# Layer norm folded into weights, a router per four batches, and expert slots planned in two halves

## The chip, the cores and the metric

The kernel runs on one core of a Trainium2 chip. The metric is the device time of the whole program in microseconds (us), the median of repeated executions. Five engines work in order, each on its own queue of instructions, and wait for one another by semaphores: PE (TensorE: matmuls, with their weight loads), DVE (VectorE), ACT (ScalarE), POOL (GpSimd) and SP (SyncE, which here only issues transfers).

## The reference, cut to what matters

`x` has 32 batches of 256 nodes with 256 features. A graph layer comes first, and then a mixture of 8 experts of which each token takes 2.

```python
x = x + gnn(_layernorm(x), adj, Wq, Wk, Wv)
x = x + ffn(_layernorm(x), Wg, bg, W1, W3, W2)

# gnn, for each batch
q, k, v = n @ Wq.T, n @ Wk.T, n @ Wv.T
rel = adj.T * (q @ k.T)
out = (rel / norm(rel, axis=-1, keepdims=True)) @ v

# ffn, over all 8192 tokens
logits = xt @ Wg + bg                    # 8 experts
top_vals, top_idx = top_k(logits, 2);  gates = softmax(top_vals)
y = sum over the two chosen experts of gate * ((silu(xt @ w1) * (xt @ w3)) @ w2)
```

## The kernel before, in words

Everything is written out by hand: each engine has its own program, and the order of the code is the order of the queue. Matmuls in full precision are made of three faster ones: an operand is split into a high part (ACT, a cast, names `_hi`) and a low part (DVE, a subtraction, names `_lo`), and `product` (L1037) multiplies hi by hi, lo by hi and hi by lo.

**Graph layer.** A step `k` of `graph_steps` works on several batches at once, each at another stage. Steps 9 to 28 are a hardware loop that takes four steps a turn; the others are written out. On PE a step does, in order: `g` = A·xn (A is Wq·Wk, made once), `v` = xn·Wv, the transposes of the second layer norm's result `xn2` (L1086), five small matmuls that count ranks for the router (L1096 to L1100), `rel` (xn·g), the transposes of the first layer norm's result `xn` (L1117), the router's logits (L1127, full precision), `mix` = rel·v (L1137, full precision, each matmul two rows of the trace) and `norm`, a column sum of rel squared (L1146). ACT normalizes twice (`xn`, L718, and `xn2`, L738) and casts; DVE makes the statistics, the low parts, the residual `x1` (L858) and, for each batch, the router: the two largest logits and their places (`max`, `max_index`), the chosen experts, the rank of each token in its expert's list, and a row number `row_u`. POOL computes three powers a step (L571, L578, L599) and writes four sets of 128 table entries a step by indirect transfers (`table<-entry,row_u`, L561): token number and gate weight, into one of four tables. In each step one piece of W1 and W3 is split as well (L684, L945).

**Between.** When all 32 batches are routed, DVE plans the 135 slots: a slot is 128 tokens of one expert, padded. POOL fetches each slot's rows of the four tables (`by_slot`, L609), PE turns them (L1158), DVE makes `ids` of them, and POOL gathers the first slots' tokens (`xg<-tokens,gather_id`, L630). W2 is loaded and split here (`split_down`, L675, and `lo_of_down`, L795).

**Experts.** For slot `s` PE does: the transposes of `h` of slot s−1 (L1199), `up1` and `up3` (twelve matmuls of 512 columns, L1037), the transposes of the next slot's tokens (L1184), and `down` of slot s−1 (twelve of 256 columns). ACT casts, applies silu (L767) and scales the result `y` by the gate (L774); POOL copies the slot's ids (L627, L639), gathers the slot after next and adds `y` to `out` by an indirect transfer (L644), each of which waits for the one before it to land.

## Time and profile before

| | us |
|---|---|
| three runs | 1017.45, 1021.79, 1022.70 |
| median | 1021.79 |
| span of the profiled execution, from first to last instruction | 1015.1 |
| graph layer, to the start of its last `mix` | 287.75 |
| from there to the first `y` | 63.1 |
| from the first `y` to the last instruction | 664.2 |

The span leaves out what lies before the first and after the last instruction; the profiled execution has no time of its own on the page, and the three runs lie 2.4 to 7.6 us above its span. PE is busy for 94% of the span. A busy PE still may wait between two instructions, since a matmul's row lasts until its result is written while the next one has begun; what a stretch costs is read from the starts.

### The profile page before, as it was taken

How to read it: one execution, taken by the hardware profiler on the slowest of the kernel's cores; microseconds unless marked ns; L12 is line 12 of the kernel's file. 1: busy time of each engine (PE TensorE's matmuls, PEld its weight loads, DVE VectorE, ACT ScalarE, POOL GpSimd, SP SyncE). 2: the span in 40 equal slices, each digit the busy share in tenths (PEclk: the TensorE clock that was granted, in tenths of full speed). 3: DMA queues.
4: the chain of work that ended last, by engine and by line, in shares of the span. 5: the costliest groups of instructions: out<-in, count | busy, mean ns of one | idle time of the engine just before them, and what ended most of it. 6: DMA issues, size and time to landing. Idle time of an engine off the chain costs nothing.

```text
span 1015.1 us, 23772 instructions
## 1 busy us (share of the span) xinstructions
PE 951.1 (94%) x6302; PEld 857.3 (84%) x6303; DVE 503.2 (50%) x1660; ACT 451.4 (44%) x939; POOL 633.1 (62%) x853
## 2 busy tenths in 40 slices
PE   6999999999961799999999999999999999999995
PEld 5999899999951688888888888888888888888884
DVE  4788889898874333333333333333333333333331
ACT  3666666666642243433443333433334433433432
POOL 2277777778766466666566665666566666656663
PEclk9999999999975799999999999999999999999998
DMA  9833233323244133333333333333333333333332
GB/s 323 268 107 95 84 93 94 91 87 93 84 129 111 26 54 57 52 53 55 55 53 52 52 56 51 52 57 52 52 57 54 54 52 56 52 52 54 54 52 32
DMA packets 67419, 77.64 MB, mean 76 GB/s; under 512 B 11076, under 2 KB 58336, under 8 KB 67392
## 3 DMA queue, kind: packets, MB, share of 16 engines
q0 software_dynamic: 30336, 36.10, 22.0%
q1 hardware_dynamic: 37056, 41.21, 13.1%
q8 instruction: 13, 0.21, 0.1%
q14 instruction: 14, 0.11, 0.1%
HBM read 40.28 MB, written 37.00 MB: 76 GB/s over the span
## 4 chain that ended last, share of the span: by engine, by line
DMA 37%; PE 26%; issue 18%; POOL 10%; ACT 4%; DVE 2%; POOLq 2%; SPq 0%; DVEq 0%; ACTq 0%
DMA out<-y,scatter_id 31%; PE bank L1037 18%; ACT y L774 4%; DMA table<-entry,row_u 4%; POOL table L561 3%; PE bank L1137 3%; POOL xg L630 2%; POOL out L644 2%; PE bank L1199 1%; POOL gather_id L627 1%; DMA x_in<-in_x 1%; DMA xg<-tokens,gather_id 1%; PE bank L1127 1%; PE bank L1146 1%; POOL rstd L599 1%
## 5 line engine op out<-in xcount | busy, mean ns | idle before, releaser
L644 POOL DMA_INDIRECT out<-y,scatter_id x135 | 215.6, 1597 | 148.5 <-ACT y L774 118.1
L1037 PE MATMUL bank<-up_hi,xgt_hi 128*128 x540 | 223.6, 414 | 1.0 <-DVE xgt_lo L1011 1.0
L1037 PE MATMUL bank<-up_hi,xgt_lo 128*128 x540 | 213.4, 395 | 0.0
L1037 PE MATMUL bank<-up_lo,xgt_hi 128*128 x540 | 212.7, 394 | 0.0
L1019 DVE TENSOR_TENSOR ht_lo<-bank,ht_hi 128x512 fp32r<-128x512 f32 x135 | 93.4, 692 | 240.4 <-ACT ht_hi L762 240.4
L630 POOL DMA_INDIRECT xg<-tokens,gather_id x135 | 134.9, 999 | 116.1 <-POOL gather_id L627 109.9
L1023 DVE TENSOR_TENSOR h<-bank,h 128x512 f32<-128x512 f32 x135 | 93.4, 691 | 187.0 <-PE bank L1037 187.0
L1037 PE MATMUL bank<-w_hi,ht_hi 128*128 x540 | 163.8, 303 | 3.3 <-issue 1.8
L561 POOL DMA_INDIRECT table<-entry,row_u x128 | 140.1, 1095 | 41.5 <-issue 36.3
L1037 PE MATMUL bank<-w_hi,ht_lo 128*128 x540 | 152.7, 283 | 0.0
L1037 PE MATMUL bank<-w_lo,ht_hi 128*128 x540 | 152.5, 282 | 0.0
L774 ACT ACTIVATE y<-bank,gates 128x256 f32<-128x256 f32 x135 | 64.1, 475 | 171.0 <-DMA out<-y,scatter_id 150.8
L767 ACT ACTIVATE h<-bank 128x512 f32<-128x512 f32 x135 | 80.7, 598 | 97.7 <-PE bank L1037 97.7
L1037 PEld LDWEIGHTS bank<-up_hi,xgt_lo 128*128 128x128 f32 x540 | 102.2, 189 | 22.2
L1037 PEld LDWEIGHTS bank<-up_hi,xgt_hi 128*128 128x128 f32 x540 | 102.6, 190 | 18.7 <-issue 1.4
L1037 PEld LDWEIGHTS bank<-up_lo,xgt_hi 128*128 128x128 f32 x540 | 102.9, 190 | 17.9
L753 ACT CAST xgt_hi<-bank 128x256 fp32r<-128x256 f32 x135 | 50.5, 374 | 141.6 <-PE bank L1184 141.6
L1037 PEld LDWEIGHTS bank<-w_hi,ht_hi 128*128 128x128 f32 x540 | 103.0, 191 | 5.0 <-issue 4.9
L627 POOL COPY gather_id<-ids 128x1 uint32 (+1 forms) x135 | 99.9, 740 | 6.5 <-DVE ids L1001 6.5
L1037 PEld LDWEIGHTS bank<-w_lo,ht_hi 128*128 128x128 f32 x540 | 103.6, 192 | 0.0
L1037 PEld LDWEIGHTS bank<-w_hi,ht_lo 128*128 128x128 f32 x540 | 103.1, 191 | 0.0
L1199 PE MATMUL bank<-ident,h 128*128 128x128 f32 x540 | 81.1, 273 | 0.0
(142 smaller groups left out, 1829.8 us busy)
## 6 DMA issues: line engine op xcount, KB each, us to landing
x_in<-in_x SPq DMA_DIRECT2D x32, 256.0 KB, 3.4
up_raw<-in_w SPq DMA_DIRECT2D x16, 512.0 KB, 7.0
out<-x SPq DMA_DIRECT2D x32, 256.0 KB, 2.2
tokens<-xn SPq DMA_DIRECT2D x32, 256.0 KB, 4.2
w_raw<-in_w SPq DMA_DIRECT2D x8, 512.0 KB, 6.1
xg<-tokens,gather_id POOLq DMA_INDIRECT x135, 2.8
out<-y,scatter_id POOLq DMA_INDIRECT x135, 3.8
table<-blank SPq DMA_DIRECT2D x4, 520.0 KB, 6.5
```

Source lines behind the costliest of these rows:

```text
L561: pool.indirect_dma_start(tables[j][:, :], bass.IndirectOffsetOnAxis(row_u[:, q, j:j + 1], 0), entry[:, q, kk, t, :], None).then_inc(entri ...
L627: pool.tensor_copy(gather_id[:, q:q + 1], ids[:, bass.ds(s.value(), 1)]).then_inc(gid_ready, 1)
L630: pool.indirect_dma_start(xg[:, q, :], None, tokens_dram[:, :], bass.IndirectOffsetOnAxis(gather_id[:, q:q + 1], 0)) \
L644: pool.indirect_dma_start(out[:, :], bass.IndirectOffsetOnAxis(scatter_id[:, q:q + 1], 0), y[:, q, :], None, compute_op=ALU.add).then_inc( ...
L753: act.copy(xgt_hi[:, :, :], xgt_ps).then_inc(xgthi_ready, 1)
L767: act.activation(h[:, :], up1_ps[:, :], ACT.Silu).then_inc(silu_ready, 1)
L774: act.activation(y[:, d.place(2), :], down_ps, ACT.Copy, scale=gates[:, bass.ds(d.value(), 1)]).then_inc(y_ready, 1)
L1019: dve.tensor_tensor(ht_lo[:, :, :], ht_ps, ht_hi[:, :, :], ALU.subtract).then_inc(htlo_ready, 1)
L1023: dve.tensor_tensor(h[:, :], up3_ps[:, :], h[:, :], ALU.mult).then_inc(h_ready, 1)
L1037: mm = pe.matmul(out_ps, left[a], right[b], start=(first and i == 0), stop=(last and i == 2))
L1137: mm = pe.matmul(mix_ps[:, t, :], rel[:, e, t * P:(t + 1) * P], v[:, e, :], start=(e == 0), stop=(e == NT - 1))
L1199: mm = pe.transpose(ht_ps[:, c, :], h[:, c * P:(c + 1) * P], ident[:, :])
```

## The change

The same outputs are computed, but much of the work is done at another place.

- The first layer norm is folded: PE transposes raw `x`, the weights of q, k and v lose their column means at the start, and the row's inverse deviation is put on afterwards, as a scale in ACT's square of rel (now two instructions of 256 columns) and in its copy of `v`. `xn` and its normalization on ACT are gone. Since the second norm works on the sum of `x` and `mix`, the router's logits are carried along as eight more columns of `v` and of `x1` (`v` has 272 columns, `mix` 264), and the transposes of `xn2`, its copy and the logit matmuls are gone.
- The router works on four batches at a time: eighteen operations on DVE spread over four steps (`route`), and nine rank matmuls (`prefix`) in every fourth step. The three powers are one operation of six columns. All entries go to one table, and no entry store waits for another.
- A step's parts stand in another order on PE: `g`, (`prefix`), `mix`, `norm`, transposes, `v`, `rel`. All steps are written out. W1 and W3 are loaded as they are needed, with three of W2's eight matrices among them (38 pieces instead of 32).
- After 20 of the 32 batches at least 73 full slots are sure to exist. They are planned in steps 27 to 29, named in step 32, and the first two slots are gathered there. The last two router groups, the rest of W2's split, 32 entry stores (one a slot in slots 1 to 32) and the plan of the other 62 slots lie in the first 38 slots, which are written out.
- Ids for gathers and scatters are copied on DVE, three slots ahead, not on POOL.

```diff
+    GROUP = 4
+    EARLY = 5
+    SA = -(-(TOP_K * EARLY_BATCHES * NODES - EXPERTS * (P - 1)) // P)
+    SB = SLOTS - SA
...
+    DX = D + E
+    DV = D + 2 * E
...
+        PIECE = 512
+        PIECES = (2 * E + SPLIT) * WEIGHTS // PIECE
+        PIECE_FIRST, PIECE_EXTRA = 3, range(6, 31, 4)
...
+                while loaded < loads and pieces_until(k + 3) >= loaded * PER_LOAD - 1:
+                    load_raw(loaded)
+                    loaded += 1
...
+                wait(pool, gid_ready, s.value(1, 1))
                 wait(pool, xgt_done, (s - 1).value())
+                rows = EARLY_BATCHES * NODES if s.i is None and s.base <= NAME_B else TOKENS + P
...
-                    pool.tensor_tensor(norm_inv[:, :], norm_sq[:, :], half[:, :], ALU.pow).then_inc(norminv_ready, 1)
-                    pool.tensor_tensor(rstd1[:, k.place(2)], var1[:, k.place(2)], half[:, :],
-                                       ALU.pow).then_inc(rstd1_ready, 1)
-                    pool.tensor_tensor(rstd2[:, :], var2[:, :], half[:, :], ALU.pow).then_inc(rstd2_ready, 1)
+                wait(pool, normsq_ready, min(BATCHES, k - 1))
+                wait(pool, var_ready, k + 1)
+                pool.tensor_tensor(pow_out[:, k % 2], pow_in[:, k % 2], half[:, :], ALU.pow).then_inc(pow_ready, 1)
...
+                if k == LAST_STEP - 3:
+                    name_slots(SA, 0, range(EARLY))
...
+                    pool.wait_ge(g_done, BATCHES)
+                    gather(Index(0))
+                    gather(Index(1))
...
+                if s.i is None and 0 <= s.base - LATE_FIRST < LATE:
+                    g, i = divmod(s.base - LATE_FIRST, GT * TOP_K)
+                    store_entry(EARLY + 1 + g, i)
...
-                    act.copy(xn2_t[:, :, :], xn2t_ps).then_inc(xn2t_ready, 1)
...
-                    for t in range(NT):
-                        act.activation(xn[:, q, t, :], x_in[:, k.place(XR), t, :], ACT.Identity,
-                                       bias=shift1[:, q, t:t + 1], scale=rstd1[:, q, t:t + 1]).then_inc(xn_ready, 1)
...
+                    for t in range(NT):
+                        act.activation(rel_sq[:, t, :], rel[:, t, :], ACT.Square,
+                                       scale=pow_out[:, m % 2, NT + t:NT + t + 1]).then_inc(relsq_ready, 1)
...
+                if s.is_step(0):
+                    act.wait_ge(rel_done, BATCHES)
+                    split_down(SPLIT + 1)
...
+                    act.wait_ge(logit_ready, NT * BATCHES)
+                    split_down(SPLIT + 2)
+                    entries(GROUPS - 2)
+                if s.is_step(1):
+                    act.wait_ge(xn2_stored[0], BATCHES // 2 * 16)
+                    act.wait_ge(xn2_ready, NT * BATCHES)
+                    split_down(SPLIT + 3)
+                    entries(GROUPS - 1)
+                    act.wait_ge(gate_ready, TOP_K * GROUPS)
+                    act.wait_ge(rowu_ready, GROUPS)
+                    act.wait_ge(xn2_stored[1], BATCHES // 2 * 16)
+                    split_down(SPLIT + 4)
...
-                        dve.max(top[:, t, :], logit[:, t, :]).then_inc(top_ready, 1)
-                        dve.max_index(top_at[:, t, :], top[:, t, :], logit[:, t, :]).then_inc(topat_ready, 1)
...
+                for t in range(NT):
+                    dve.scalar_tensor_tensor(logit[:, g % 2, (b % GROUP) * NT + t, :], x1[:, b % 2, t, D:],
+                                             pow_out[:, k % 2, 2 * NT + t:2 * NT + t + 1], bg_sb[:, :],
+                                             ALU.mult, ALU.add).then_inc(logit_ready, 1)
...
+                if (s + 3).within(SLOTS):
+                    gather_no(s + 3)
+                if s.within(SLOTS):
+                    scatter_no(s)
+                if s.is_step(0):
+                    logits(LAST_STEP)
+                    for n in range(5):
+                        route(last - 1, 3, n)
+                    split_down(SPLIT + 1)
+                    for j in range(3):
+                        for n in range(4):
+                            route(last, j, n)
+                    split_down(SPLIT + 2)
+                if s.is_step(1):
+                    for n in range(5):
+                        route(last, 3, n)
+                    split_down(SPLIT + 3)
+                    split_down(SPLIT + 4)
...
-                        for c in range(DC):
-                            mm = pe.transpose(xn2t_ps[:, c, t * P:(t + 1) * P],
-                                              xn2[:, b.place(2), t, c * P:(c + 1) * P], ident[:, :])
...
-                    for t in range(NT):
-                        for e in range(DC):
-                            mm = pe.matmul(logit_ps[:, t, :], xn2_t[:, e, t * P:(t + 1) * P], wg_sb[:, e, :],
-                                           start=(e == 0), stop=(e == DC - 1))
...
+                pe.matmul(rank_ps, before[:, :], either[:, :, :], start=True, stop=False)
+                for t in range(GT):
+                    mm = pe.matmul(rank_ps[:, t + 1:, :], ones_bf[:, 0:1].to_broadcast([P, P]),
+                                   either[:, t, :].unsqueeze(1).to_broadcast([P, GT - t, E]),
+                                   start=False, stop=(t == GT - 1))
+                mm.then_inc(prefix_done, 1)
...
+                    for t in range(NT):
+                        for e in range(NT):
+                            mm = pe.matmul(mix_ps[:, t, 0:DX], rel[:, e, chunk(t)], v[:, e, :],
+                                           start=(e == 0), stop=(e == NT - 1))
...
+                if k == LAST_STEP - 2:
+                    pe.wait_ge(normsq_ready, m + 1)
+                    by_row(SA, 0)
...
+                    for t in range(NT):
+                        for e in range(DC):
+                            mm = product(v_ps[:, t, 0:DV], (hi[:, e, chunk(t)], lo[:, e, chunk(t)]),
                                          (wvt_hi[:, e, :], wvt_lo[:, e, :]), e == 0, e == DC - 1)
...
+                if s.is_step(0):
+                    prefix(GROUPS - 2, BATCHES)
+                if s.is_step(1):
+                    prefix(GROUPS - 1, BATCHES)
+                    pe.wait_ge(down_lo_ready, E - SPLIT)
+                if s.is_step(NAME_B + 2):
+                    by_row(SB, 1)
+                    pe.wait_ge(experts_ready, 2)
```

PE, graph layer, before: around the rank matmuls of a step, `bank` is any bank of PSUM, and the first and last rows belong to `v` and `rel`.

```order
L1037 MATMUL bank<-wvt_hi,xnt_lo 128x256
L1086 MATMUL bank<-ident,xn_125 128x128 x4
L1096 MATMUL bank<-either,before 128x8
L1097 MATMUL bank<-either,before 128x8
L1098 MATMUL bank<-either,ones 128x8
L1099 MATMUL bank<-either,ones 128x8
L1100 MATMUL bank<-either,ones 128x8
L1037 MATMUL bank<-g_hi,xnt_hi 128x256
```

And PE, before, the end of the same step; the last row is `g` of the next.

```order
L1037 MATMUL bank<-g_hi,xnt_lo 128x256
L1117 MATMUL bank<-ident,xn 128x128 x4
L1127 MATMUL bank<-wg_sb,xn_t 128x8 x4
L1137 MATMUL bank<-v,rel 128x256 x4
L1146 MATMUL bank<-ones_col,sq_sum 128x1 x2
L1037 MATMUL bank<-xnt_hi,at_hi 128x256
```

PE after, in one of the steps with a `prefix` (its last two matmuls stand first); `bank_m` holds `mix`, `bank_s` the norm, `bank_x` the transposes of raw `x`, and the last row is the first of `v`.

```order
L1277 MATMUL bank_s<-either,kept_79 128x16
L1277 MATMUL bank_s<-either,kept_79 128x8
L1343 MATMUL bank_m<-v,rel 128x264 x4
L1354 MATMUL bank_s<-packed_93,sq_sum 128x1 x2
L1308 MATMUL bank_x<-ident,x_in 128x128 x4
L1262 MATMUL bank_v<-wvt_hi,xt_hi_88 128x272
```

The two sets of small matmuls are gone, and `mix` and `v` are 8 and 16 columns wider.

ACT before, from the last split of W2 to the second slot's `y`.

```order
L704 ACTIVATE entry<-margin 128x2 x2
L675 CAST w_hi<-w_raw 128x1024 x6
L749 COPY gates<-bank 128x128
L753 CAST xgt_hi<-bank 128x256
L767 ACT_TABLE_LOAD
L767 ACTIVATE h<-bank 128x512
L753 CAST xgt_hi<-bank 128x256
L778 COPY gates<-bank 128x7
L762 CAST ht_hi<-bank 128x512
L767 ACTIVATE h<-bank 128x512
L753 CAST xgt_hi<-bank 128x256
L774 ACTIVATE y<-bank,gates 128x256
```

ACT after, in slots 0 and 1: `w_hi` are splits of W2, `xn_92` is the last batch's second norm, `kept_76<-packed_93` the sigmoids of a router group's gates.

```order
L682 CAST w_hi<-w_raw 128x1024
L689 ACTIVATE xn_92<-x_91,packed_93 128x256 x2
L682 CAST w_hi<-w_raw 128x1024
L697 COPY kept_76<-kept_76 128x16
L702 ACT_TABLE_LOAD
L702 ACTIVATE kept_76<-packed_93 128x8 x2
L772 CAST ht_hi<-bank_v 128x512
L776 ACT_TABLE_LOAD
L776 ACTIVATE h<-bank_x 128x512
L707 CAST xgt_hi<-bank_v 128x256
L682 CAST w_hi<-w_raw 128x1024
L697 COPY kept_76<-kept_76 128x16
```

Splits, gates and three of the five table loads now stand between the first slots' silu, and one more sigmoid and one more silu with a load each follow.

DVE before, between the plan and the second slot.

```order
L990 TENSOR_SCALAR weights_at<-expert_f 1x135
L795 TENSOR_TENSOR w_lo<-w_raw,w_hi 128x1024 x3
L998 TENSOR_SCALAR is_pad_63<-bank,pad_id 128x128
L1001 SCALAR_TENSOR_TENSOR ids<-bank,is_pad_63 128x128
L795 TENSOR_TENSOR w_lo<-w_raw,w_hi 128x1024 x3
L1011 TENSOR_TENSOR xgt_lo<-bank,xgt_hi 128x256
L1023 TENSOR_TENSOR h<-bank,h 128x512
L1011 TENSOR_TENSOR xgt_lo<-bank,xgt_hi 128x256
L998 TENSOR_SCALAR is_pad_79<-bank,pad_id 128x7
L1001 SCALAR_TENSOR_TENSOR ids<-bank,is_pad_79 128x7
L1019 TENSOR_TENSOR ht_lo<-bank,ht_hi 128x512
L1023 TENSOR_TENSOR h<-bank,h 128x512
```

DVE after, from the first `h` of the experts: logits of the last batch, a router group's last part, a split of W2, and the beginning of the last group.

```order
L1229 TENSOR_TENSOR h<-bank_g,h 128x512
L1086 TENSOR_TENSOR xgt_lo<-bank_v,xgt_hi 128x256
L1077 COPY kept_78<-kept_78 128x1
L1081 COPY kept_78<-kept_78 128x1
L1123 SCALAR_TENSOR_TENSOR packed_93<-packed_93 128x2
L1131 SCALAR_TENSOR_TENSOR logit<-x_91,packed_93 128x8 x2
L891 TENSOR_TENSOR match<-bank_s,kept_76 128x64
L898 TENSOR_TENSOR kept_76<-bank_s,kept_76 128x8
L905 TENSOR_TENSOR chosen<-chosen,match 128x128
L911 TENSOR_REDUCE packed_93<-chosen 128x16
L919 TENSOR_SCALAR kept_78<-packed_93 128x16
L835 TENSOR_TENSOR w_lo<-w_raw,w_hi 128x1024
```

The router's last parts now stand behind the first `h` and ahead of the first `ht_lo`.

## Rows read from the trace of the kernel before

**Rows 1.** Busy time by stretch: engine busy us (instructions), PE clock, DMA share, GB/s.

```profile
20.88:287.75 266.87, 263.90 (x2114) 252.39 (x2114) 232.31 (x1123) 166.64 (x361) 191.89 (x260) 1.00 0.37 112
287.75:350.89 63.14, 25.63 (x132) 21.64 (x132) 30.36 (x112) 18.73 (x34) 36.53 (x43) 0.59 0.39 97
350.89:1002.73 651.84, 647.73 (x3992) 571.50 (x3990) 231.82 (x399) 258.13 (x533) 397.04 (x528) 1.00 0.33 53
```

**Rows 2.** PE's timeline, one step: start us, us, engine, line, operation.

```profile
36.91 1.97 PE L1137 MATMUL bank<-v,rel 128*128 128x256 f32 x8
38.72 0.50 PE L1146 MATMUL bank<-ones_col,sq_sum 128*128 128x1 f32 x4
...
42.04 0.60 PE L1086 MATMUL bank<-ident,xn 128*128 128x128 f32 x4
42.48 0.17 PE L1096 MATMUL bank<-either,before 128*128 128x8 bf16 x1
...
44.12 0.60 PE L1117 MATMUL bank<-ident,xn 128*128 128x128 f32 x4
44.55 0.96 PE L1127 MATMUL bank<-wg_sb,xn_t 128*128 128x8 f32 x8
45.37 1.97 PE L1137 MATMUL bank<-v,rel 128*128 128x256 f32 x8
```

**Rows 3.** First and last mix of the graph layer (PE timeline).

```profile
20.88 1.99 PE L1137 MATMUL bank<-v,rel 128*128 128x256 f32 x8 [0.42 <-DVE rel L912]
...
287.75 1.99 PE L1137 MATMUL bank<-v,rel 128*128 128x256 f32 x8
```

**Rows 4.** DVE's longest wait in 100:260 us: busy us, mean ns, idle before.

```profile
L922 DVE SCALAR_TENSOR_TENSOR shift<-mean,rstd 128x2 f32<-128x2 f32 x18 | 2.9, 160 | 7.5 <-POOL rstd L599 7.5
```

**Rows 5.** PE between graph layer and experts (timeline; idle before, releaser).

```profile
325.94 3.75 PE L1158 MATMUL bank<-ident,by_slot 128*128 128x128 f32 x16 [20.26 <-DMA by_slot<-table,table_row_u]
335.45 0.69 PE L1184 MATMUL bank<-ident,xg 128*128 128x128 f32 x2 [5.76 <-DMA xg<-tokens,gather_id]
337.14 0.79 PE L1037 MATMUL bank<-up_hi,xgt_hi 128*128 x1 [1.00 <-DVE xgt_lo L1011]
...
341.92 0.38 PE L1184 MATMUL bank<-ident,xg 128*128 128x128 f32 x2
```

**Rows 6.** Granted clock around that stretch (windows, as rows 1).

```profile
293.00:294.00 1.00, 0.56 (x6) 0.47 (x5) 0.85 (x6) 0.00 (x0) 0.00 (x0) 0.77 0.39 116
...
345.00:346.00 1.00, 1.00 (x4) 0.71 (x3) 0.42 (x1) 0.54 (x1) 0.18 (x1) 0.50 0.00 0
```

**Rows 7.** The table load of ACT there, and all of its y.

```profile
336.57 1.28 ACT L767 ACT_TABLE_LOAD   x1
...
L774 ACT ACTIVATE y<-bank,gates x135: 474/474/477, 350.9 to 1005.0; 128x256 f32<-128x256 f32 x135
```

**Rows 8.** DVE's chained small operations and its w2 splits.

```profile
308.35 0.17 DVE L958 TENSOR_SCALAR count_i<-count_i 128x8 int32<-128x8 int32 x1
308.56 0.17 DVE L960 TENSOR_SCALAR slots_i<-count_i 128x8 int32<-128x8 int32 x1
...
L795 DVE TENSOR_TENSOR w_lo<-w_raw,w_hi 128x1024 fp32r<-128x1024 f32 x8 | 9.3, 1213 | 0.0
```

**Rows 9.** POOL's last entry store and first slot table gather.

```profile
320.53 0.96 POOL L561 DMA_INDIRECT table<-entry,row_u  x1 [0.31 <-issue]
321.80 0.99 POOL L609 DMA_INDIRECT by_slot<-table,table_row_u  x1 [0.30 <-issue]
```

**Rows 10.** POOL in one slot of the expert loop.

```profile
603.48 1.00 POOL L630 DMA_INDIRECT xg<-tokens,gather_id  x1 [0.90 <-POOL gather_id L627]
...
605.69 1.60 POOL L644 DMA_INDIRECT out<-y,scatter_id  x1 [1.01 <-ACT y L774]
```

**Rows 11.** POOL's last two scatters.

```profile
1002.73 1.56 POOL L644 DMA_INDIRECT out<-y,scatter_id  x1 [2.81 <-DMA out<-y,scatter_id]
...
1007.32 1.56 POOL L644 DMA_INDIRECT out<-y,scatter_id  x1 [2.81 <-DMA out<-y,scatter_id]
```

More of the change, by code:

```diff
@@ L32 @@
 UNROLL = 4
+LOWEST = -3.0e38
 class Index:
@@ L527, in _ @@
+            assert loaded == loads
+            b = BATCHES - 1
+            sp.wait_ge(xn2_ready, NT * BATCHES)
+            sp.dma_start(batch_rows(token_rows, b), xn2[:, b % 2]).then_inc(xn2_stored[b % 2], 16)
         @block.gpsimd
@@ L1052, in _ @@
             mm.then_inc(wvt_done, 1)
[L1054 to L1073 removed]
+            pe.wait_ge(a_lo_ready, 1)
```

1492 lines of the change are left out of this document (832 added, 660 removed).

## The prediction

> **What bounds the kernel now.** I read the busy time by stretch first [rows 1]. In the graph layer and in the experts PE has almost no time off; between them lies a stretch of 63.14 us in which PE is busy for 25.63 and the clock's mean is 0.59. So there are three parts: 31 steps from the first to the last `mix`, a hole, and 135 slots.
>
> One graph step in PE's timeline, from `mix` to `mix`, takes 45.37 − 36.91 = 8.46 us without a wait [rows 2]; the mean of 31 is (287.75 − 20.88) / 31 = 8.61 [rows 3]. DVE is nearly as full: 232.31 us in that stretch [rows 1], 7.5 a step, and it also waits, longest for POOL's power, 7.5 us over 18 steps or 0.4 each [rows 4]. PE leads, DVE is close behind.
>
> In the hole PE waits 20.26 us for the slots' table rows to arrive and 5.76 for the first tokens, and then takes 341.92 − 337.14 = 4.78 us for `up` of slot 0 [rows 5]. The 24 matmuls of `g` and `v`, as many columns, take 42.04 − 38.72 − 0.50 = 2.82 in the graph step [rows 2]. The clock fell within 293 to 294, soon after PE had run dry, and was again at the lower of its two levels (1.2 of 2.4 GHz) at 345 [rows 6].
>
> In the experts the first `y` starts at 350.9 and the last at 1005.0 [rows 7]: 654.1 / 134 = 4.88 us a slot, with PE busy for 647.73 of 651.84 us and DVE for 231.82 [rows 1].
>
> **The change part by part.** The sum is made against the span of 1015.1 us.
>
> *Graph step.* Gone from PE are the transposes of `xn2`, 42.48 − 42.04 = 0.44; the logits, 45.37 − 44.55 = 0.82; and the five rank matmuls, which with `rel` take 44.12 − 42.48 = 1.64, of which `rel`, twelve matmuls like those of `g`, is about half of 2.82 and a hand-over: 0.15 for the ranks. That is 1.41. Added are 8 columns to 256 in `mix` (1.81 × 8/256 = 0.06), 16 to 256 in `v` (0.09), and nine rank matmuls every fourth step; at the size of the old five, somewhat wider, 0.35, or 0.09 a step. So PE alone needs 8.46 − 1.41 + 0.24 = 7.3 [rows 2].
>
> DVE loses some 20 small operations a step and gains 4.5 (18 in four steps), two for the logits and now and then a piece of W2. A small operation costs 0.21 where it waits for the one before [rows 8], less than half where it does not. With 0.1 for each that goes and 0.2 for each that comes, DVE's 7.5 becomes 7.5 − 2.0 + 1.3 = 6.8, plus some 0.3 of waits: 7.1. That is under PE's 7.3, but not in every step. In each fourth step the last router part (five operations on larger tiles, after `prefix`) and a second weight piece of some 0.6 (half of a W2 split of 1.213, [rows 8]) meet, and DVE needs about 8.0. Mean: (3 × 7.3 + 8.0) / 4 = 7.5. Ends: 7.3 if DVE catches up in the lighter steps, 8.3 if it keeps its old load and its waits. Gain 31 × (8.61 − 7.5) = 34.4 (40.6 to 9.6).
>
> ACT loses the normalization of `x` and the copy of `xn2`, and gains a second square, a second copy of `v` and three small operations: less than before in total, 166.64 of 266.87 us [rows 1]. Costed at nothing as long as its square of rel is done when DVE comes to the sum of squares; if late, it is part of the 8.3. POOL has one power instead of three and the same four stores a step, at 0.31 + 0.96 = 1.27 each [rows 9]: nothing.
>
> *Start.* The weights' column means come ahead of A: two DVE passes over 512 columns (0.6 each) and ACT's shift, partly while loads arrive. I take +0.5 (0 to +3).
>
> *Naming inside the layer.* In step 32 PE stands at the 73 slots' rows until they are there. From issue to PE's use it was 325.94 − 321.80 = 4.1 us for four such gathers [rows 5, 9]; the one gather is queued on POOL behind two stores, and PE reaches it early in the step. Behind it wait `v` and `rel` of the last batch. +1.5 (0 to +4).
>
> *The hole.* From the last `mix` to the first `y` it was 350.9 − 287.75 = 63.1 [rows 3, 7]. After the change the same stretch is a chain on DVE and ACT, counted from that `mix`:
> - `mix` and norm 2.3 [rows 2]; transposes, cast and low part of slot 0's tokens 337.14 − 335.45 = 1.7 [rows 5]; `up` of slot 0 starts at 4.0.
> - Meanwhile the last `x1` waits for a power that stands behind two gathers and two stores on POOL (to 4.9); then `x1`, router and logits 2.0, statistics 1.3, a W2 split 1.2: 9.4. `h`, the next token's low part and the ids 1.4: 10.8.
> - Last logits 0.4, five router operations at 0.25 (0.21 for a small one, [rows 8]) and a split 1.2: 13.7. Thirteen router operations 3.3 and a split 1.2: 18.2.
> - `ht_lo`, `h` and `xgt_lo` of the next slot 1.8, five router operations 1.3: 21.3. ACT's last split waits for the row numbers, 1.1, then DVE's 1.2: 23.6. `down` of slot 0, 1.4 or twice that at the lower level: the first `y` at 25 to 26.4; I take 26.5.
>
> Of the four added table loads, at 1.28 [rows 7], two silu loads and one sigmoid load lie beside DVE's work in this chain; without that cover they are 3.8. So 63.1 − 26.5 = 36.6 gained. Ends of the new stretch: 20, if half of DVE's chain lies beside other work, and 45, if each router operation costs twice as much, the loads are not covered and the third slot's tokens, behind eight stores and two powers on POOL, come last.
>
> What the page on the table loads says is put beside this: the Trainium skill, "ScalarE: Activation LUTs", What ACT_TABLE_LOAD costs, gives about 1283 ns for a load and about 1380 more for a drain at each switch of set. The trace agrees on the load; whether there is a drain it cannot show, since ACT then waited for PE. By the page the sum would be up to 3 × 1.38 = 4.1 us longer, 958.
>
> *Clock.* PE's low activity in the new hole, some 20 us, drops it to the lower level too. Before, that cost 4.78 − 2.82 = 2.0 in `up` of slot 0 and about as much once more near 345 [rows 5, 6], all ahead of the first `y`. Now it comes behind it: +3.5 (0 to +4).
>
> *Slots.* PE's work in a slot is the same. POOL loses the id copies, after which it waited 0.90 before the gather [rows 10], and in 32 slots gains a store of 1.27: gather 1.0, scatter 1.6, store and gaps stay under 4.88. DVE gains two tiny copies and has two thirds of its time free; plan parts of up to 2 us fit ahead of `ht_lo`. At the end, scatters ran 1007.32 − 1002.73 = 4.59 apart, 2.81 of it waiting for the landing [rows 11], with the id copy inside; without it the tail is 1 shorter, and in the loop late gathers may give back another 1. −2 (−5 to +3).
>
> **Sum.** 1015.1 − 34.4 + 0.5 + 1.5 − 36.6 + 3.5 − 2 = 947.6 us of span. The median run lies 6.7 above the profiled span, so 954.
>
> **The rivals.**
> 1. *DVE becomes the bound of the graph layer* at its old 7.5 plus waits and pieces, 8.3 a step. For it: DVE is busy for 87% now [rows 1], and the router's operations are four times as wide. Against it: twenty operations go. 954 + 31 × 0.8 = 979. Chance 0.18.
> 2. *The head of the experts eats more*: ACT's table loads and splits and POOL's stores, not DVE, set the chain, and it lasts 38.5. Five loads at 1.28 are 6.4 [rows 7], and gates stand ahead of silu in two slots; against it, DVE's own chain covers most. 954 + 12 = 966. The page of the Trainium skill cited above leans this way. Chance 0.12.
> 3. *Slower: a ring in the slots.* DVE now makes `xgt_lo` only after the scatter of four slots ago has landed, and the ids for POOL besides. If scatters came more than 5.4 us apart, every slot would wait; the point at which all is lost is (1021.8 − 954) / 135 = 0.5 us a slot, and at 0.6 the time is 1035. For it: scatters took 4.59 at their fastest, near 4.88 [rows 7, 11]. Against it: the landing would have to grow by 0.8, and DVE looks back four slots. Chance 0.04.
>
> **How the numbers follow.** My forecast has 0.62, its own range 940 to 966; 0.04 is left for faster than 940, where DVE keeps to 7.3 and the chain to 20. The range for 8 in 10 takes in rival 2 and most of rival 1: 938 to 982. A measurement of this kernel tells 0.5% (5 us) from no change. Faster by over that: the forecast, rivals 1 and 2 and the rest, 0.95 with a little taken off; slower is rival 3, 0.04; 0.01 between.
>
> **What would show it.** Right: PE's `mix` to `mix` about 7.3 in three steps and 8 in the fourth; the last `mix` near 255; first `y` some 27 after it, with DVE's router and splits as releasers; slots still at 4.85. Wrong: DVE without idle in a step over 8; PE in the head waiting for a gather or for ACT; a scatter releasing DVE's `xgt_lo` in most slots.

## The result, and the profile after

The changed kernel took 992.36 us (median of 4, 991.56 to 997.1) beside 1021.69 for the kernel before: a ratio of 0.972, 95% interval 0.969 to 0.976. Timed twice more beside the experiments it took 983.8 and 986.0, ratios 0.966 (0.964 to 0.967) and 0.968 (0.966 to 0.971). It is faster by 3%, but the forecast was 954 and its range ended at 982: of the 68 us forecast, 29 came, and 33 to 34 in the two later timings. The profiled execution has a span of 990.6 us and was timed at 992.36.

These are the windows of that execution that answer to [rows 1]: the first to the last `mix`, the last `mix` to the first `y`, the slots 0 to 32, the rest of the slots (columns as there).

```profile
22.82:268.93 246.11, 227.40 (x1657) 211.16 (x1655) 204.23 (x724) 148.94 (x395) 141.71 (x124) 0.97 0.66 136
268.93:300.79 31.86, 13.56 (x78) 11.29 (x79) 19.05 (x63) 17.19 (x30) 13.73 (x12) 0.75 0.44 98
300.79:488.80 188.01, 170.27 (x993) 141.58 (x992) 67.88 (x188) 67.11 (x134) 117.35 (x98) 1.00 0.43 47
488.80:978.90 490.10, 487.88 (x3018) 431.84 (x3016) 191.75 (x499) 194.32 (x403) 258.18 (x200) 1.00 0.33 53
```

Put beside the forecast, piece by piece (us):

| piece | before | forecast | after |
|---|---|---|---|
| start to the first `mix` | 20.9 | 21.4 | 22.8 |
| first to last `mix`, 31 steps | 266.9 | 234.0 | 246.1 |
| last `mix` to first `y` | 63.1 | 26.5 | 31.9 |
| first to last `y` (300.8 to 978.9) | 654.1 | 655.6 | 678.1 |
| behind the last `y` | 10.1 | 10.1 | 11.7 |
| span | 1015.1 | 947.6 | 990.6 |

The largest miss, 22.5, is in the slots, where nearly nothing was expected to happen. The two lower windows say where: in slots 0 to 32 PE is busy for 170.27 of 188.01 us, behind them for 487.88 of 490.10, as before. 33 slots at 5.70 instead of 4.85 are 28 us; the later ones take 4.85. The forecast had 655.6 / 134 = 4.89 for every slot, which gives 5 of the 28 back.

What PE waited for in the graph layer and in the head is in its timeline, which answers to [rows 3, 5] (in brackets the idle time ahead and its releaser):

```profile
112.77 0.58 PE L1354 MATMUL bank_s<-packed,sq_sum 128*128 128x1 f32 x4 [2.25 <-DVE kept L898]
...
220.18 2.05 PE L1343 MATMUL bank_m<-v,rel 128*128 128x264 f32 x8 [1.36 <-DVE rel L1152]
...
262.10 1.10 PE L1285 MATMUL bank_s<-ident,by_slot 73*128 73x73 f32 x4 [6.53 <-DMA by_slot<-table,kept]
...
268.93 2.05 PE L1343 MATMUL bank_m<-v,rel 128*128 128x264 f32 x8 [0.78 <-DVE rel L1152]
...
291.49 0.69 PE L1388 MATMUL bank_v<-ident,xg 128*128 128x128 f32 x2 [9.98 <-DMA xg<-tokens,kept]
...
297.83 0.58 PE L1262 MATMUL bank_r<-w_hi,ht_hi 128*128 x1 [5.33 <-DVE w_lo L835]
```

The first row is one of three steps that were stretched (11.1, 8.7 and 9.4 us). The second is one of three steps in which VectorE's `rel` comes late, by 1.36 to 1.76 us. Then PE stands for 6.53 us at the transfer of the 73 slots' rows, for 9.98 at the tokens of slot 2, and for 5.33 at the last split of W2. In all other steps the distance from `mix` to `mix` is 6.95 (before the router has a group) to 7.62, most of it 7.3.

In the slots, GpSimd's timeline of one slot with an entry store shows scatter, store and gather in a row, and the next scatter waiting for `y`:

```profile
398.58 1.62 POOL L612 DMA_INDIRECT out<-y,kept  x1 [0.65 <-issue]
400.51 0.98 POOL L580 DMA_INDIRECT table<-kept,kept  x1 [0.30 <-issue]
401.79 0.99 POOL L602 DMA_INDIRECT xg<-tokens,kept  x1 [0.30 <-issue]
405.12 1.63 POOL L612 DMA_INDIRECT out<-y,kept  x1 [2.35 <-ACT y L800]
```

Of all gathers from 361 to 450 us (16), the trace gives who waited for them and how long they took from issue to landing:

```profile
L602 POOL DMA_INDIRECT xg<-tokens,kept x16: 984/988/991, 362.1 to 448.0; - x16
...
  PEld bank_v L1388: 11.0, 10
  PE bank_v L1388: 7.0, 9
...
DMA to landing us min/median/max: 3.5/3.9/5.1
```

In the same stretch of the kernel before nobody waited for one of the 18 gathers there, and they landed sooner:

```profile
DMA to landing us min/median/max: 2.7/2.8/2.9
```

### The profile page after: what moved, and what is told of

The parts are those of the page before. It is cut to its first block, busy times and chain, and to the rows that moved or that the text cites. A ratio compares the mean times of both kernels' runs of the same rounds, so it can differ in the third digit from the quotient of the medians.

```text
span 990.6 us, 21001 instructions
## 1 busy us (share of the span) xinstructions
PE 914.3 (92%) x5826; PEld 810.2 (82%) x5827; DVE 492.8 (50%) x1507; ACT 435.8 (44%) x975; POOL 538.4 (54%) x455
## 4 chain that ended last, share of the span: by engine, by line
PE 53%; DMA 8%; issue 5%; POOL 3%; ACT 1%; DVE 0%; POOLq 0%
PE bank_r L1262 17%; PE bank_x L1262 14%; PE bank_g L1262 14%; DMA xg<-tokens,kept 7%; PE bank_v L1405 5%; PE bank_v L1388 3%; POOL table L580 2%; DMA out<-y,kept 1%; POOL out L612 1%; ACT y L800 1%; POOL xg L602 0%; POOL by_slot L591 0%; ACT L702 0%; DVE w_lo L835 0%; POOLq L75 0%
## 5 line engine op out<-in xcount | busy, mean ns | idle before, releaser
L612 POOL DMA_INDIRECT out<-y,kept x135 | 214.9, 1592 | 269.0 <-ACT y L800 169.3
L1262 PE MATMUL bank_r<-w_hi,ht_hi 128*128 x540 | 164.6, 305 | 12.7 <-issue 5.7
L602 POOL DMA_INDIRECT xg<-tokens,kept x135 | 133.6, 990 | 43.1 <-issue 38.0
L1262 PE MATMUL bank_r<-w_hi,ht_lo 128*128 x540 | 153.2, 284 | 0.0
L1262 PE MATMUL bank_r<-w_lo,ht_hi 128*128 x540 | 153.2, 284 | 0.0
L580 POOL DMA_INDIRECT table<-kept,kept x128 | 127.4, 996 | 38.8 <-issue 37.3
L1262 PE MATMUL bank_x<-up_hi,xgt_hi 128*128 x270 | 117.3, 434 | 1.0 <-DVE xgt_lo L1086 1.0
L1262 PE MATMUL bank_x<-up_hi,xgt_lo 128*128 x270 | 106.7, 395 | 0.0
L1262 PE MATMUL bank_x<-up_lo,xgt_hi 128*128 x270 | 106.2, 393 | 0.0
L1262 PE MATMUL bank_g<-up_hi,xgt_lo 128*128 x270 | 105.5, 391 | 0.0
```

Of the source, the lines that this page charges most:

```text
L580: pool.indirect_dma_start(table[:, :], bass.IndirectOffsetOnAxis(row_u[:, g % 2, kk, tile:tile + 1], 0), entry[:, g % 2, kk, tile, :], Non ...
L602: pool.indirect_dma_start(xg[:, q, :], None, tokens_dram[0:rows, :], bass.IndirectOffsetOnAxis(gather_id[:, s.place(4):s.place(4) + 1], 0)) \
L612: pool.indirect_dma_start(out[:, :], bass.IndirectOffsetOnAxis(scatter_id[:, s.place(4):s.place(4) + 1], 0), y[:, q, :], None, compute_op= ...
L1262: mm = pe.matmul(out_ps, left[a], right[b], start=(first_k and i == 0), stop=(last_k and i == 2))
```

## The experiments

The times of the changed kernel that they are read against are 983.8, 986.0 and 992.4; each run has its own timing of the kernel before beside it, and ratios are to those.

### The slots: where the entry store stands

`e1_store_first` swaps two statements of GpSimd's slot:

```diff
+                if s.i is None and 0 <= s.base - LATE_FIRST < LATE:
+                    g, i = divmod(s.base - LATE_FIRST, GT * TOP_K)
+                    store_entry(EARLY + 1 + g, i)
                 if (s - 1).within(SLOTS):
                     add(s - 1)
-                if s.i is None and 0 <= s.base - LATE_FIRST < LATE:
...
```

> In slots 1 to 32 the entry store goes ahead of the scatter-add instead of behind it. Changed kernel as it stands: 33 slots between the y of slot 0 (300.79) and that of slot 33 (488.80) take 188.0 us, 5.70 each, where 4.85 each would be 160. Theory O, the place of the store: it stands between the scatter, which starts only when y is there, and the gather of the next step, and so makes that gather start 1.28 us later; TensorE then waits for xg. With the store issued while GpSimd waits for y, these slots go back to 4.85 to 4.95: about 25 us less, 964 to 970. Rival Q, the transfers: 128 small descriptors more per slot in the same queue make gathers land in 4.1 instead of 2.8 us wherever the store stands; then the slots stay above 5.4 and the time above 983. By both, what lies ahead of the first y (300.8) stays.

Measured: 963.0 us, ratio 0.946 (0.943 to 0.950). Slots 0 to 32 take 5.00 each instead of 5.70. GpSimd's timeline now has the store ahead of the scatter, and the gather right behind the scatter; below it the gathers' landing in the same stretch as above.

```profile
398.04 0.97 POOL L580 DMA_INDIRECT table<-kept,kept  x1 [0.30 <-issue]
399.51 1.61 POOL L612 DMA_INDIRECT out<-y,kept  x1 [0.50 <-issue]
401.43 1.00 POOL L602 DMA_INDIRECT xg<-tokens,kept  x1 [0.30 <-issue]
```

```profile
  PE bank_v L1388: 1.0, 1
...
DMA to landing us min/median/max: 2.7/2.8/3.5
```

The same 128 small descriptors go out in every slot, and the gathers land in 2.8 us again. Theory O holds, though 5.00 a slot is a little over its 4.85 to 4.95 and 963.0 a little under its 964 to 970, and rival Q falls: what cost 21 to 29 us (by the three timings of the changed kernel; 33 × 0.70 = 23 by the slots) was the place of the store, not its presence. A store between scatter and gather costs twice: the gather starts 401.79 − 398.58 = 3.21 us behind the scatter instead of 401.43 − 399.51 = 1.92, and it lands after 3.9 instead of 2.8. The Trainium skill ("DMA: Bandwidth & Descriptors", Two DMAs through the same engine are not ordered) says that within one queue of one DMA engine descriptors start in order; a landing of 3.9 us right behind a store and 2.8 without one fits that, but no run here looks into such a queue.

`e2_no_late_stores` leaves the 32 stores out, which prices their presence:

```diff
-                if s.i is None and 0 <= s.base - LATE_FIRST < LATE:
-                    g, i = divmod(s.base - LATE_FIRST, GT * TOP_K)
-                    store_entry(EARLY + 1 + g, i)
...
-                    name_slots(SB, 1, range(EARLY, GROUPS))
+                    name_slots(SB, 1, range(EARLY, EARLY + 1))
```

> The 32 entry stores in slots 1 to 32 are left out altogether (the tokens of the last two groups are then in no table, and their slots run on padding rows; the number of slots, gathers and scatters is the same). This prices the presence of the stores, and e1_store_first their place. Theory O: 4.85 a slot, 962 to 967, and no more than 4 us below e1_store_first. Rival Q: also 962 to 967 here, but 15 us or more below e1_store_first.

Measured: 959.4, ratio 0.942 (0.938 to 0.946), 4.87 a slot, under its range by 2.6: 3.6 below `e1_store_first`, with overlapping intervals. By the slots of the profiles, the 32 stores cost 33 × (5.00 − 4.87) = 4 us in the one place and 33 × (5.70 − 4.87) = 27 in the other.

### The head: three waits in a row

`e3_gather2_first` takes the gather of slot 2, for which PE stood 9.98 us, ahead of the last step's power and stores. In the changed kernel GpSimd had these in front of it:

```profile
278.95 1.36 POOL L628 TENSOR_TENSOR packed<-packed 128x6 f32<-128x6 f32 x1
280.51 1.05 POOL L580 DMA_INDIRECT table<-kept,kept  x1 [0.20 <-issue]
281.86 2.00 POOL L580 DMA_INDIRECT table<-kept,kept  x1 [0.30 <-issue]
...
284.30 1.01 POOL L602 DMA_INDIRECT xg<-tokens,kept  x1 [0.17 <-issue]
```

```diff
+                first = 0 if k == LAST_STEP else each // 2
+                if k == LAST_STEP:
+                    gather(Index(2))
                 if storing:
-                    for i in range(each // 2):
+                    for i in range(first):
...
-                if (s + 2).within(SLOTS):
+                if (s + 2).within(SLOTS) and not s.is_step(0):
                     gather(s + 2)
```

> In the last step of the graph layer GpSimd issues the gather of slot 2 ahead of the rsqrt and of the step's four entry stores, instead of behind them (it was issued at 284.30 and landed near 291.5, and TensorE stood idle from 281.5 to 291.5 for it). Theory G: these 10 us go, and then the wait for the last W2 splits (5.3 us now) grows to about 9 or 10, because ScalarE's chain of splits, entries and table loads ends near 292 instead of 297.8: first y 294 to 296 instead of 300.8, time 986 to 989. Rival A, ScalarE: its table loads and copies ahead of the last splits bind the head by themselves; the first y comes at 299 or later and the time is 991 or more.

Measured: 982.2, ratio 0.965 (0.962 to 0.967), not to be told from the changed kernel's 983.8 (0.966). PE's waits in the head:

```profile
283.46 0.69 PE L1391 MATMUL bank_v<-ident,xg 128*128 128x128 f32 x2 [2.33 <-DMA xg<-tokens,kept]
...
293.19 0.57 PE L1265 MATMUL bank_r<-w_hi,ht_hi 128*128 x1 [8.72 <-DVE w_lo L838]
```

The wait for the tokens fell from 9.98 to 2.33, and the wait for the last W2 split grew from 5.33 to 8.72, as theory G has it. But last `mix` to first `y` is 296.15 − 266.99 = 29.2 against 31.9, 31.6 and 30.7 in three profiles of the changed kernel. So a wait of 10 us was worth 1.5 to 2.7: the splits behind it were nearly as late. The gather itself gained less than its new place: it now starts at 273.81, and PE has the tokens 9.65 us later, where it was 291.49 − 284.30 = 7.19.

`e5_three` joins `e1_store_first`, `e3_gather2_first` and `e4_tokens_first` (below):

> The three edits together: entry store ahead of the scatter-add in slots, gather of slot 2 ahead of the last step's rsqrt and stores, store of the normalised rows ahead of the raw load. From e1_store_first (963.0): its first y stands 30.4 us behind its last mix, and e3_gather2_first had 29.2, so 1 to 3 us less by the gather; slots 1 to 32 as there. 958 to 962 if the stretched steps are luck (e1_store_first had none in its profile); 954 to 958 if the place of the token store is worth something by itself.

Measured: 960.3, ratio 0.944 (0.942 to 0.946); last `mix` to first `y` 29.0. That is the range for stretched steps that are luck, not the one for a gain by the store's place. This kernel is the base of the experiments that follow in this section.

`e6_three_rows_later` lets PE work while the naming's rows come:

```diff
                     if k == LAST_STEP - 1:
+                        by_row(SA, 0)
                         pe.wait_ge(ids_ready, 1)
...
-                if k == LAST_STEP - 2:
-                    pe.wait_ge(normsq_ready, m + 1)
-                    by_row(SA, 0)
```

and moves ScalarE's copy of the gates and VectorE's `name_tokens` from step 32 to step 33.

> As e5_three, and TensorE transposes the named slots' rows (by_row) behind the last mix instead of ahead of the last projections, ScalarE and VectorE read them one step later to match. Theory W, the place of the wait: TensorE's 7 us wait for the by_slot transfer then covers the projections (3.3 us), VectorE's rel and the mix (2 us); the last mix starts 6 to 8 us earlier, the chain transfer, names, gather, transposition, first up product (9.9 us from landing to first up product) sets the first slot, and the time is 2.5 to 4 us below e5_three. Rival N: the chain from the naming to the first slot bounds wholly, so the first y moves by less than 1 us.

Measured: 962.1, ratio 0.944 (0.942 to 0.946): no gain. PE's timeline:

```profile
255.97 3.56 PE L1346 MATMUL bank_m<-v,rel 128*128 128x264 f32 x8 [3.28 <-DVE rel L1155]
...
264.55 0.69 PE L1389 MATMUL bank_v<-ident,xg 128*128 128x128 f32 x2 [2.97 <-DMA xg<-tokens,kept]
...
279.82 0.69 PE L1389 MATMUL bank_v<-ident,xg 128*128 128x128 f32 x2 [3.40 <-DMA xg<-tokens,kept]
...
291.74 0.57 PE L1265 MATMUL bank_r<-w_hi,ht_hi 128*128 x1 [10.90 <-DVE w_lo L838]
```

The last `mix` starts at 255.97, 232.3 us behind the first instead of 239.9, and the gain is gone by the first `y`: from the first `mix` to that it is 271.1 against 268.9. PE waits 3.0 and 3.4 us for tokens and 10.90 for the split. (The profiled execution is the slowest of the five, 965.8.) Theory W falls. The names now come later by what PE does first, and gathers, stores and powers queue behind them on GpSimd: its first gather of tokens starts 5.7 us behind the last `mix`, in `e5_three` 4.4 us ahead of it.

`e7_three_no_sigmoid` takes four table loads out of ScalarE's chain:

```diff
-                    act.activation(entry[:, g % 2, kk, :, 1], margin[:, :], ACT.Sigmoid,
+                    act.activation(entry[:, g % 2, kk, :, 1], margin[:, :],
+                                   ACT.Sigmoid if g < GROUPS - 2 else ACT.Copy,
```

> As e5_three, but the gates of the last two groups are the bare margins, without the sigmoid (their outputs are scaled wrongly): that takes four table loads of 1.28 us out of ScalarE's chain between the last mix and the first y. Theory D: of the four only the one behind ScalarE's wait for the store of the normalised rows lies on the path (that wait was 2.4 us in e3_gather2_first and grows by what is taken ahead of it): 1.3 to 2.5 us less than e5_three. Rival A: ScalarE's own chain bounds the head, all four count: 4 to 5.5 us less.

Measured: 958.8, ratio 0.942 (0.940 to 0.944), 1.5 below `e5_three` with overlapping intervals; last `mix` to first `y` 28.4 instead of 29.0. ScalarE's timeline has no load there, and a longer wait in its place:

```profile
279.19 0.37 ACT L711 CAST xgt_hi<-bank_v 128x256 fp32r<-128x256 f32 x1 [0.49 <-PE bank_v L1392]
279.46 1.05 ACT L685 CAST w_hi<-w_raw 128x1024 fp32r<-128x1024 f32 x1
284.20 0.21 ACT L700 COPY kept<-kept 128x16 f32<-128x16 f32 x1 [3.69 <-DMA table<-kept,kept]
...
284.64 1.04 ACT L685 CAST w_hi<-w_raw 128x1024 fp32r<-128x1024 f32 x1
```

The wait is for group 5's entries to leave the buffer that group 7 needs; it was 0.69 in `e5_three`. Rival A's 4 to 5.5 us are not there: the loads lay beside a transfer. Theory D's 1.3 to 2.5 fits the time, but that difference is not clear of noise.

`e8_naming_first` issues the naming ahead of two stores in step 31:

```diff
+                if k == LAST_STEP - 3:
+                    name_slots(SA, 0, range(EARLY))
                 if storing:
                     for i in range(first, each):
                         store_entry(g, j * each + i)
-                if k == LAST_STEP - 3:
...
```

> As e5_three (960.3), and in step 31 GpSimd issues the naming gather (by_slot) ahead of that step's last two entry stores instead of behind them: it went out at 246.12 in e5_three with no wait ahead of it, so it can go out 2.6 us earlier. Theory P, the place in GpSimd's queue: it lands 2.6 to 5 us earlier, TensorE's 6.7 us wait for it shrinks by as much, and so does the time from the first mix to the first y (268.9 in e5_three): 264 to 267, 955 to 958. Rival T, the splits: the last W2 splits, which wait for group 5's stores to land and for the loads, bound the first y as they did in e6_three_rows_later; then the first mix to the first y stays at 268 to 270 and the time within 959 to 962.

Measured: 957.7 (954.5 to 961.6), ratio 0.940 (0.937 to 0.943). PE's wait for the rows is 5.56 instead of 6.69 and first `mix` to first `y` 268.3 instead of 268.9: the profile is in rival T's range, the time in theory P's, the interval overlaps that of `e5_three`, and it is not settled.

`e9_no_group5_stores` leaves the 16 stores of group 5 out of the layer's last four steps, and with them ScalarE's and VectorE's waits until these stores have landed:

```diff
-                storing = 0 <= g <= EARLY
+                storing = 0 <= g < EARLY
...
-                    name_slots(SB, 1, range(EARLY, GROUPS))
+                    name_slots(SB, 1, range(EARLY + 1, GROUPS))
...
-                if g >= 2:
+                if g >= 2 and g - 2 != EARLY:
```

> As e8_naming_first, and the 16 entry stores of group 5 in the last four steps of the graph layer, and the waits for them, are left out (that group's tokens are in no table, their slots run on padding). This prices what the stores cost between the naming and the first y. Theory P and T agree that they take queue time; the theory that the head is bound by GpSimd's and the DMA's queue of stores says 5 us or more less than e8_naming_first (first mix to first y under 262); the rival that ScalarE's chain of splits, sigmoids and table loads bounds it says less than 2 us.

Measured: 954.3 (948.9 to 956.0), ratio 0.936 (0.933 to 0.938). First `mix` to first `y` is 262.3, 5.9 below `e8_naming_first`; the median times differ by 3.5. In PE's timeline no wait for tokens is left in the head (4.62 in `e8_naming_first`; the gather of slot 2 lands 3.0 us after its issue instead of 10.3), the one for the rows is 4.07 instead of 5.56, and the last split still ends the head, with 6.81 instead of 8.03:

```profile
252.62 1.10 PE L1288 MATMUL bank_s<-ident,by_slot 73*128 73x73 f32 x4 [4.07 <-DMA by_slot<-table,kept]
...
281.78 0.58 PE L1265 MATMUL bank_r<-w_hi,ht_hi 128*128 x1 [6.81 <-DVE w_lo L838]
```

So these stores and the waits for them were worth 3 to 6 us between naming and first `y`, the largest of the prices found there, through all three of PE's waits at once. How much of that is GpSimd's queue, how much the transfers and how much the two waits was not tested apart. PE's last wait still ends with VectorE's part of a split, which follows ScalarE's; how much of the rest is ScalarE's chain was not tested alone. One more link in that chain is a load of W2: ScalarE waits 2.85 us for it in `e8_naming_first`, and 0.30 in `e3_gather2_first`, which lacks the edit of `e4_tokens_first` (below) that puts a store ahead of these loads too; whether that makes the wait was not tested. A version that keeps the stores but frees the entries' buffer earlier (a third buffer) was not tried.

### The steps

`e4_tokens_first` is about the three stretched steps. In the changed kernel ScalarE waited for the store of the normalised rows there, which SyncE issues behind a raw weight load of 512 KB:

```diff
+                b = k - 4
+                if is_batch(b):
+                    wait(sp, xn2_ready, NT * (b + 1))
+                    sp.dma_start(batch_rows(token_rows, b), xn2[:, b % 2]).then_inc(xn2_stored[b % 2], 16)
                 while loaded < loads and pieces_until(k + 3) >= loaded * PER_LOAD - 1:
                     load_raw(loaded)
...
```

> In the graph layer SyncE issues the store of the normalised rows ahead of the step's raw weight load instead of behind it. Theory S, the place in SyncE's queue: ScalarE's waits for this store (10.8 us in 4 waits between 100 and 240 us) go, and with them the stretched steps at 108 (11.1 us), 163 and 172 (8.7 and 9.4), which come back to 7.3 or 7.6: 3 to 7 us less, 985 to 989. Rival C, the DMA engines as a whole: they are 0.7 to 0.9 busy in that stretch, the store lands as late wherever it stands, the three steps stay above 8.5, and the time stays within 991 to 994.

Measured: 983.8, ratio 0.966 (0.963 to 0.969). Since `e1_store_first` and `e2_no_late_stores`, which have the same graph layer as the changed kernel, lacked most of the stretch, the changed kernel itself was run again, twice:

> The changed kernel once more, unedited, because the kernels with the store ahead of the scatter-add and without late stores have the very same graph layer, and their profiled runs lack the three stretched steps (11.1, 8.7 and 9.4 us) that the first profiled run of the changed kernel has. Theory S (the store of the normalised rows behind the raw load makes those steps): they come again, at the same steps, and the median is 990 to 994. Theory L: they are luck of the DMA, and what e4_tokens_first gained over the changed kernel (983.8 against 992.4) is mostly that; then the steps are elsewhere or absent, and the median of this run is 982 to 989.

Measured: 983.8, ratio 0.966 (0.964 to 0.967), in theory L's range.

> The changed kernel unedited once more, for its spread: 992.4 the first time, 983.8 the second. If the first was a matter of the chip or the moment, 982 to 988; if the second was, 990 to 995. In its profile slots 1 to 32 take 5.6 to 5.8 us each by theory O either way, and the steps of the slot plan 8.6, 9.0 and 9.1 to 9.7.

Measured: 986.0, ratio 0.968 (0.966 to 0.971), in the lower range. This profile has the stretched steps again at the same three places (10.4, 8.8 and 9.1 us), the one before had two of 7.8 and 8.0. The waits from 100 to 185 us in the third profile have the store in them (total, times, longest):

```profile
ACT xn L689 <- DMA tokens<-xn: 7.9, 3, 2.6
...
PE bank_s L1354 <- DVE kept L898: 3.0, 2, 1.5
```

In `e4_tokens_first` neither line is there. Of six profiles with the old order all have a step stretched by 0.2 to 3.5 us in that part; of seven with the new one, one has (by 0.5). By this count the place lets the stretch happen, the half of theory S that holds. Its size, 0.2 to 6 us in a run, and the steps that it hits change between runs of the same kernel, as theory L has it; what sets them is not shown. The times do not show a gain by the place: `e4_tokens_first` equals the changed kernel's second timing.

`e10_plan_behind_g` is on the three steps with late `rel`. On `e8_naming_first`, VectorE's timeline shows the slot plan's one-partition operations directly ahead of that `rel`:

```profile
222.24 0.16 DVE L1033 TENSOR_TENSOR kept<-kept 128x1 uint32<-128x1 f32 x1
222.31 0.24 DVE L1006 TENSOR_SCALAR kept<-slot_free,kept 1x73 f32<-1x73 f32 x1
222.59 0.60 DVE L1009 SCALAR_TENSOR_TENSOR kept<-slot_free,kept 1x73 f32<-1x73 f32 x2
223.12 0.67 DVE L1155 TENSOR_TENSOR rel<-bank_r,adj_sb 128x512 f32<-128x512 f32 x1
```

```diff
                     dve.tensor_tensor(g_lo[:, :, :], g_ps, g_hi[:, :, :], ALU.subtract).then_inc(glo_ready, 1)
+                planned = k - 1 - (ROUTE + EARLY * GROUP)
+                if 0 <= planned < 3:
+                    plan_first(planned)
...
-                planned = k - (ROUTE + EARLY * GROUP)
-                if 0 <= planned < 3:
-                    plan_first(planned)
```

> As e8_naming_first (957.7), and VectorE runs the three parts of the first slot plan behind g_lo of the next step instead of directly ahead of that step's rel. In e8_naming_first these parts took 1.30, 1.75 and 1.69 us right ahead of rel, and the three steps 8.60, 9.04 and 9.07 us, where steps of their kind take 7.61, 7.28 and 7.31: 4.5 us in all. Theory R, the place: rel is what TensorE's mix waits for, and behind g_lo VectorE has time (TensorE needs g_lo only for the rel product, and VectorE waits 0.65 us a little later anyway); the three steps fall to 7.3 to 8.3, 2 to 4 us less in all, 954 to 956. Rival F, VectorE is full: wherever these operations stand they lengthen the step by their own time; the sum of the steps over the ordinary ones stays at 4 to 5 us, one step later.

Measured: 958.6 (956.1 to 961.6), ratio 0.941 (0.938 to 0.943): as `e8_naming_first`. PE's `mix` in these steps, of `e8_naming_first` and then of `e10_plan_behind_g`:

```profile
206.20 2.05 PE L1346 MATMUL bank_m<-v,rel 128*128 128x264 f32 x8
...
214.80 2.05 PE L1346 MATMUL bank_m<-v,rel 128*128 128x264 f32 x8 [1.36 <-DVE rel L1155]
...
223.84 2.05 PE L1346 MATMUL bank_m<-v,rel 128*128 128x264 f32 x8 [1.78 <-DVE rel L1155]
...
232.91 2.05 PE L1346 MATMUL bank_m<-v,rel 128*128 128x264 f32 x8 [1.58 <-DVE rel L1155]
```

```profile
204.03 2.05 PE L1346 MATMUL bank_m<-v,rel 128*128 128x264 f32 x8
...
211.32 2.05 PE L1346 MATMUL bank_m<-v,rel 128*128 128x264 f32 x8
...
219.89 2.05 PE L1346 MATMUL bank_m<-v,rel 128*128 128x264 f32 x8 [0.94 <-DVE rel L1155]
...
229.09 2.05 PE L1346 MATMUL bank_m<-v,rel 128*128 128x264 f32 x8 [0.60 <-DVE rel L1155]
...
238.44 2.05 PE L1346 MATMUL bank_m<-v,rel 128*128 128x264 f32 x8 [0.52 <-DVE rel L1155]
```

Before, 8.60, 9.04 and 9.07; now 8.57, 9.20 and 9.35, one step later; the five steps from there on take 247.82 − 206.20 = 41.6 and 245.74 − 204.03 = 41.7. Theory R falls: in both places 1.3 to 1.75 us of plan lengthen a step by nearly that. Rival F, that VectorE is full, is not shown by it, for VectorE still waits in two of the three lengthened steps, here in the second:

```profile
226.99 0.89 DVE L1209 SCALAR_TENSOR_TENSOR x<-bank_m,packed,x_in 128x264 f32<-128x264 f32 x2 [0.65 <-POOL packed L631]
```

The wait is for GpSimd's power, which starts when VectorE's statistics are there, and the new place of the plan is ahead of these statistics, so that the power is late as well. A place between the statistics and this operation, where 0.65 us a step is free, was not tried.

## Why the prediction was wrong

Its direction and the order of its two large gains were right; the size was wrong by 38 us: 43 in the span, less 4.9 because span to time was 1.8 instead of the 6.7 taken. The 6.7 set a median of several runs against the span of one; in the timings of the kernel before beside the experiments, time less span of the same execution is 2.0 to 2.2.

**The step that failed most is "Slots"**: "in 32 slots gains a store of 1.27: gather 1.0, scatter 1.6, store and gaps stay under 4.88", −2 (−5 to +3). It measured +24 (654.1 to 678.1). The addition was right, GpSimd has 0.99 + 1.62 + 0.98 and three gaps of 0.30, 4.5 us, in 4.85. But the sum of GpSimd's times is not what bounds a slot: its scatter starts when `y` is there, and all that stands between scatter and gather delays the gather, which PE needs. `e1_store_first` shows this, by taking 21 to 29 us back with two statements swapped. Rival 3 looked at the right place, a ring through GpSimd, but at the scatter's landing; in slots 0 to 32 `xgt_lo` waited for a scatter for 7.2 us in 5 slots, PE for tokens for 11.8 us in 17. In `e1_store_first` no such wait of `xgt_lo` is left, and one of PE's.

**"Naming inside the layer", +1.5 (0 to +4), was mis-sized.** The step with the wait took 15.75 instead of 7.4, +8.4, because the gather was reckoned to be in use 4.1 us after its issue and took 7.7 to land among stores, loads and rows. And the plan on VectorE, not costed inside the layer at all, made three steps 9.26, 9.04 and 9.06 instead of 7.28, 7.31 and 7.37, +5.4. `e6_three_rows_later` and `e10_plan_behind_g` moved the wait and the plan to one other place each, and the time stayed.

**"Graph step" was nearly right**: three steps at 7.3 and a fourth at 7.6 instead of 8.0. Without naming, plan and the three stretched steps (6.1 us, a store behind a load in SyncE's queue, which stood in no term) the mean is 7.3, 7.5 was taken, and rival 1's 8.3, with VectorE as the bound, came only in the steps of the plan. So the 12.1 us by which this row of the table is over are 6.9 of naming, 5.4 of plan and 6.1 of stretch, less 6.3 for the 7.3.

**"The hole", 26.5, measured 31.9.** First `up` was as reckoned, 272.59 − 268.93 = 3.7 behind the last `mix` (4.0). The gather of slot 2 "behind eight stores and two powers" stood in the text only as an end of the range, and is what happened. It was not the price, though: `e3_gather2_first` got 1.5 to 2.7 for it, `e7_three_no_sigmoid` 0.6 to 1.5 for four table loads, `e9_no_group5_stores` 3 to 6 for 16 stores and the waits for them. Rival 2 had the engines right (ScalarE's splits, GpSimd's stores) and the loads wrong.

**"Clock", +3.5, was too dear.** The granted clock fell in the head as expected (0.75 over 31.9 us), but it was full again about 1 us behind the first `y`, and the one slot that it could lengthen took 5.35 instead of 4.85 in this profile: 0.5 at most. Start and tail are 1.4 and 1.6 over; the first `mix` lies at 21.7 to 24.0 in the kernels here that share that code, so the start is within its spread.

The fastest version that does all the work, `e8_naming_first`, takes 957.7 us, ratio 0.940 (0.937 to 0.943) to the kernel before: the changed kernel's work in another order. `e5_three` and `e10_plan_behind_g` are not told from it. Left open is why the changed kernel took 992 the first time and 984 to 986 in two later timings; the kernel before, beside it, was slower by some 3 us the first time too (1021.7 against 1017.8 and 1019.2).

## What to carry to other kernels

Where an engine both waits for an event and serves the next step, don't add up its occupancy: list what stands between that event and the instruction that someone else waits for, and put optional work ahead of the wait, not behind it. In a head with several chains of like length, price a wait by what is late next, since removing one of 10 us may be worth 2. When work is moved from a hole into a full loop, cost every operation of it there: on an engine that is 83% busy over the layer (204.23 of 246.11 us) even small chained ones lengthened the step.

## What the runs showed of the hardware

A table load on ScalarE shows no pause beside it here. In the changed kernel the load starts 0.02 us after the cast ahead of it ended and silu follows at its end:

```profile
284.20 0.56 ACT L772 CAST ht_hi<-bank_v 128x512 fp32r<-128x512 f32 x1
284.78 1.28 ACT L776 ACT_TABLE_LOAD   x1
286.08 0.60 ACT L776 ACTIVATE h<-bank_x 128x512 f32<-128x512 f32 x1
```

The Trainium skill ("ScalarE: Activation LUTs", What ACT_TABLE_LOAD costs) gives 1283 ns for the load, which agrees with 1.28, and some 1380 ns of drain besides, of which this timeline has nothing; the measurement decides.

How long an indirect gather takes from issue to landing changes with what else is under way: 2.8 us in the median behind a scatter, 3.9 behind a scatter and a store, some 7 (issue to PE's use) for slot 2 in the changed kernel, behind eight stores. What stands ahead in GpSimd's queue alone does not set it: with the last four of these stores behind it, the gather of slot 2 landed after 10.3 us in `e8_naming_first`, and after 3.0 in `e9_no_group5_stores`, without group 5's stores. The naming gather of 73 rows landed after 7.7 us in the graph layer (DMA engines 0.66 busy in the mean), that of the other 62 after 4.5 in the slots. GpSimd's power on six columns took 1.60 us in the mean; it did not end a wait of PE's, but VectorE waited for it 20 times, 12.8 us in all.
